# Row maxima taken bank by bank, and the patch copies and an image load shared out over other engines

## The diff under test

The wide maxima are one operation for each of the two banks, each of which waits only for its own bank; max_done counts three for a unit. The two copies of the image that is shifted in its columns move from VectorE to ScalarE. The second image's rows for img_up are loaded by GpSimd's queue, ahead of gamma and beta, and no longer by ScalarE's. On VectorE the copy of the identity (ident_r) moves behind the patch copies. The scores stage of TensorE waits bank by bank where a tensor still holds scores.

```diff
--- before.py
+++ after.py
@@ -199,7 +199,8 @@
             return w, SMALL[w].index(what)
 
 
-        img_in, up_in, zero_in = sem("img_in"), sem("up_in"), sem("zero_in")
+        img_in, zero_in = sem("img_in"), sem("zero_in")
+        up_in = [sem(f"up_in{b}") for b in range(B)]
         first_in = sem("first_in")
         pad_done = sem("pad_done")
         patches_done = sem("patches_done")
@@ -323,6 +324,14 @@
                     d = d.rearrange("d (e n) -> d e n", e=blocks)
                 queue.dma_start(d, rows(slice(r0, r1))).then_inc(done, 16)
 
+        def load_upper(queue, b):
+            rows = x[b, :, SHIFT:IMG - SHIFT, :].rearrange("c (i r) w -> i c (r w)", r=PATCH)
+            queue.dma_start(img_up[B + b:B * G:B, :, :].rearrange("i (c r) w -> i c (r w)", c=C),
+                            rows).then_inc(up_in[b], 16)
+
+        def patch_view(k, j0=0):
+            return patches[:, j0:G, FK * k:FK * k + FK].rearrange("p j (r c) -> p j r c", c=PATCH)
+
         @block.sync
         def _(sp):
             x_rows = x.rearrange("b c (i r) w -> b i c (r w)", r=PATCH)
@@ -382,6 +391,7 @@
                 pool.wait_ge(pool_step, step[0])
 
 
+            load_upper(pool, 1)
             for n, vec in enumerate((tok_gamma, tok_beta)):
                 pool.dma_start(gb_rows[n:n + 1, :], vec.rearrange("(a n) -> a n", a=1)).then_inc(gb_in, 16)
             link(nc.gpsimd.memset(ident[:], 0.0))
@@ -465,13 +475,17 @@
 
         @block.scalar
         def _(act):
-            for b in range(B):
-
-                rows = x[b, :, SHIFT:IMG - SHIFT, :].rearrange("c (i r) w -> i c (r w)", r=PATCH)
-                act.dma_start(img_up[B + b:B * G:B, :, :].rearrange("i (c r) w -> i c (r w)", c=C),
-                              rows).then_inc(up_in, 16)
+            load_upper(act, 0)
             act.wait_ge(warm_set, 1)
             nc.scalar.activation(first_act[:], warm[:, 0:1], ACT.Identity)
+            act.wait_ge(img_in, 16 * B)
+            nc.scalar.activation(
+                patch_view(2, 1),
+                img[:, :, SHIFT:IMG - SHIFT].rearrange("p r (j c) -> p j r c", c=PATCH),
+                ACT.Copy).then_inc(patches_done, 1)
+            act.wait_ge(pad_done, 1)
+            nc.scalar.activation(patch_view(2)[:, 0, :, SHIFT:PATCH], img[:, :, 0:SHIFT],
+                                 ACT.Copy).then_inc(patches_done, 1)
             act.wait_ge(patches_done, 4)
             regroup(act, 1)
 
@@ -659,26 +673,19 @@
             nc.vector.memset(minus_mean[:], -1.0 / F).then_inc(mean_set, 1)
             nc.vector.memset(ones[:], 1.0).then_inc(mean_set, 1)
             nc.vector.memset(tok_bias[:], 0.0).then_inc(tokw_zero, 1)
-            dve.wait_ge(idents, 1)
-            nc.vector.tensor_copy(ident_r[:], ident[:]).then_inc(idents, 1)
-
-            def patch_view(k, j0=0):
-                return patches[:, j0:G, FK * k:FK * k + FK].rearrange("p j (r c) -> p j r c", c=PATCH)
 
             dve.wait_ge(img_in, 16 * B)
             nc.vector.tensor_copy(patch_view(0), img[:].rearrange("p r (j c) -> p j r c", c=PATCH))\
                 .then_inc(patches_done, 1)
-            nc.vector.tensor_copy(
-                patch_view(2, 1),
-                img[:, :, SHIFT:IMG - SHIFT].rearrange("p r (j c) -> p j r c", c=PATCH)).then_inc(patches_done, 1)
-            dve.wait_ge(pad_done, 1)
-            nc.vector.tensor_copy(patch_view(2)[:, 0, :, SHIFT:PATCH], img[:, :, 0:SHIFT]).then_inc(patches_done, 1)
-            dve.wait_ge(up_in, 16 * B)
+            dve.wait_ge(up_in[0], 16)
+            dve.wait_ge(up_in[1], 16)
             dve.wait_ge(first_in, 16)
             dve.wait_ge(zero_in, 1)
             nc.vector.tensor_copy(patch_view(1), img_up[:].rearrange("p r (j c) -> p j r c", c=PATCH))\
                 .then_inc(patches_done, 1)
 
+            dve.wait_ge(idents, 1)
+            nc.vector.tensor_copy(ident_r[:], ident[:]).then_inc(idents, 1)
             dve.wait_ge(gb_in, 16 * 2)
             nc.vector.tensor_copy(gb_planes[:].rearrange("a (c q) -> a c q", c=F // 16),
                                   gb_rows[:].rearrange("a (q c) -> a c q", c=F // 16)).then_inc(gb_ordered, 1)
@@ -742,10 +749,11 @@
             def wide_maxima(u):
 
                 a, _ = big_use(("scores", u))
-                dve.wait_ge(wide_scores, 2 * u + 2)
-                nc.vector.tensor_reduce(neg_max[:, u % 2, 1, :],
-                                        big[a][:, 0:2 * 512].rearrange("p (g k) -> p g k", g=HG),
-                                        AX.X, ALU.max, negate=True).then_inc(max_done, 1)
+                for i in range(2):
+                    dve.wait_ge(wide_scores, 2 * u + i + 1)
+                    nc.vector.tensor_reduce(neg_max[:, u % 2, 1, 2 * i:2 * i + 2],
+                                            big[a][:, 512 * i:512 * i + 512].rearrange("p (g k) -> p g k", g=2),
+                                            AX.X, ALU.max, negate=True).then_inc(max_done, 1)
 
             def narrow_maxima(u):
                 a, m = big_use(("scores", u))
@@ -760,7 +768,7 @@
                     w, n = small_use(("max_t", u - 2))
                     dve.wait_ge(small_full[w], n + 1)
                 p = u % 2
-                dve.wait_ge(max_done, 2 * u + 2)
+                dve.wait_ge(max_done, 3 * u + 3)
                 whole = neg_max[:, p, :, :].rearrange("p i (o n) -> p i o n", o=2)
                 high, low = (max_parts[:, p, :, :, :, c].rearrange("p i n o -> p i o n") for c in range(2))
                 link(nc.vector.tensor_copy(high, whole))
@@ -925,7 +933,7 @@
                     "tok_t": (ft_done, n + 1), "tok": (h_in, n + 1),
                     "x2_t": (xf_done, n + 1 if n < TPB else NT),
                     "qkv": (lo_done, 2 * n + 2), "turn": (turned[0], n + 1),
-                    "scores": (max_done, 2 * n + 2), "max_t": (maxt_done, 2 * n + 2),
+                    "scores": (max_done, 3 * n + 3), "max_t": (maxt_done, 2 * n + 2),
                     "expo": (exp_done, n + 1), "pv": (pv_read, n + 1),
                     "proj": (h_out, n + 1),
                     "x3_t": (xlo_done, 2 * (n + 1)), "route": (logit_in, n + 1),
@@ -1005,17 +1013,15 @@
 
                 a, m = big_use(("scores", u))
                 held = BIG[2 * (m - 1) + a] if m else None
-                if held and held[0] == "scores":
-                    pe.wait_ge(max_done, 2 * held[1] + 1)
-                else:
+                if not (held and held[0] == "scores"):
                     big_ready(("scores", u))
                 b, g = u // NG, u % NG
                 areas = [(big[a][:, 0:512].rearrange("p (g k) -> p g k", g=2), S, P),
                          (big[a][:, 512:1024].rearrange("p (g k) -> p g k", g=2), S, P),
                          (big[a][:, 1024:1536].rearrange("p (g k) -> p g k", g=HG), P, 0)]
-                for area, width, q0 in areas:
-                    if held and held[0] == "scores" and width == P:
-                        pe.wait_ge(max_done, 2 * held[1] + 2)
+                for n, (area, width, q0) in enumerate(areas):
+                    if held and held[0] == "scores":
+                        pe.wait_ge(max_done, 3 * held[1] + n + 1)
                     mm(area[:, :, width - P:width], ident_b[:],
                        later[:].unsqueeze(1).to_broadcast([P, 512 // width, P]), skip_group_check=True)
                 pe.wait_ge(turned[g], TPB * (b + 1))
```

## What the kernel has to compute

```python
xp = jnp.pad(x, ((0, 0), (0, 0), (s, s), (s, s)))            # s = 2
x_up = xp[..., :-2 * s, s:-s]
x_left = xp[..., s:-s, :-2 * s]
out = jnp.concatenate([x, x_up, x_left], axis=1)             # then 4 x 4 patches -> (B, 256, 144)
out = (out - mu) * rsqrt(var + 1e-05) * ln_gamma + ln_beta
h = out @ W + b                                              # (B, 256, 192)

scores = jnp.einsum('bqhd,bkhd->bhqk', q, k) / scale         # q, k, v from layernorm(h)
attn = softmax(where(causal, scores, -inf))
h = h + jnp.einsum('bhqk,bkhd->bqhd', attn, v) @ W_proj + b_proj

idx = argmax(router(layernorm(h)))                           # one of 4 experts for each token
h = h + expert[idx](layernorm(h)) + layernorm(h)
```

## The kernel as it stood

| what | value |
|---|---|
| time, median of 3 runs | 83.51 us (83.28 to 83.55) |
| the profiled execution's own time | 83.2 us |
| span of the profiled execution | 81.1 us |
| granted TensorE clock, mean | 1.0 |
| TensorE matmuls busy | 74.5 us (92%) |
| VectorE busy | 51.3 us (63%) |
| ScalarE busy | 39.5 us (49%) |
| GpSimd busy | 23.8 us (29%) |
| chain that ended last | PE 60%, DVE 15%, ACT 13%, issue 6%, POOL 3% |
| img, from issue to landing (2 DMAs, the first issued at 0.81 us) | 2.4 us |
| gb_rows, from issue to landing (2 DMAs) | 2.3 and 2.0 us |
| ScalarE's table load, its first work | 3.25 to 4.53 us |
| regroup DMAs issued from | 5.46 us |
| eight score matmuls of unit 0 (three banks) | 20.74 to 21.67 us |

### Its profile

How to read it: one execution, slowest core, us unless ns; L and a number is a source line. 1 busy time by engine, 2 the same in 40 slices (tenths; PEclk the granted TensorE clock), 3 DMA queues, 4 the chain that set the end, 5 groups by cost and what they waited for, 6 DMA issues and landing times.

```text
span 81.1 us, 1611 instructions
## 1 busy us (share of the span) xinstructions
PE 74.5 (92%) x574; PEld 57.8 (71%) x574; DVE 51.3 (63%) x155; ACT 39.5 (49%) x66; POOL 23.8 (29%) x51
## 2 busy tenths in 40 slices
PE   3968999999989999999999899998999999999970
PEld 1324987889658587699655766576779889998960
DVE  4693969479699916862668999817885744431110
ACT  0338341479908395589940548797600704006100
POOL 4788682300900036006050003096600052000000
PEclk9999999999999999999999999999999999999999
DMA  0333889000570000000000000000000001100011
GB/s 0 73 78 80 237 219 208 10 4 3 142 219 11 2 7 0 8 0 0 0 0 0 4 0 0 8 0 0 0 8 0 0 0 49 49 0 0 0 49 49
DMA packets 4580, 3.08 MB, mean 38 GB/s; under 512 B 1027, under 2 KB 4377, under 8 KB 4574
## 3 DMA queue, kind: packets, MB, share of 16 engines
q1 hardware_dynamic: 4190, 2.82, 13.4%
q10 hardware_dynamic: 256, 0.17, 0.8%
q0 software_dynamic: 128, 0.00, 0.1%
HBM read 2.29 MB, written 0.39 MB: 33 GB/s over the span
## 4 chain that ended last, share of the span: by engine, by line
PE 60%; DVE 15%; ACT 13%; issue 6%; POOL 3%; POOLq 0%; DVEq 0%; ACTq 0%
PE small L954 27%; PE big L954 25%; PE big L991 4%; ACT qk_t L568 4%; DVE neg_max L746 3%; ACT probs L578 3%; POOL gb_rows L386 2%; DVE neg_max L753 2%; ACT hidden L585 1%; ACT qk_t L559 1%; DVE xt L716 1%; DVE h L865 1%; ACT tokw_scaled L485 1%; PE small L964 1%; DVE stats L869 1%
## 5 line engine op out<-in xcount | busy, mean ns | idle before, releaser
L436 POOL TENSOR_SCALAR_AFFINE_SELECT probs<-probs 128x512 f32<-128x512 f32 x12 | 7.3, 633 | 16.7 <-ACT probs L578 16.7
L954 PEld LDWEIGHTS big<-qk_t 64*128 64x128 f32 x96 | 9.5, 185 | 3.4 <-issue 2.4
L954 PE MATMUL big<-qk_t 64*128 64x128 f32 (+1 forms) x96 | 11.5, 306 | 0.2
L427 POOL TENSOR_TENSOR rstd<-var_eps,minus_half 128x1 f32<-128x1 f32 (+1 forms) x8 | 5.1, 641 | 21.4 <-DVE var_eps L699 21.4
L578 ACT ACTIVATE probs<-big 128x1536 f32<-128x1536 f32 x6 | 8.7, 1450 | 3.1 <-PE big L954 2.6
L568 ACT ACTIVATE qk_t<-small 2x512 fp32r<-2x512 f32 x12 | 7.0, 583 | 5.6 <-PE small L1042 5.5
L954 PE MATMUL big<-warm 128*128 128x512 bf16 x26 | 8.3, 441 | 1.3 <-DVE warm L653 1.3
L954 PE MATMUL small<-w_sb,hidden 128*128 128x192 f32 x48 | 8.6, 331 | 0.3
L746 DVE TENSOR_REDUCE neg_max<-big 128x4 f32<-128x1024 f32 x6 | 7.3, 1216 | 2.2 <-PE big L954 2.1
L585 ACT ACTIVATE hidden<-big 128x512 f32<-128x512 f32 x6 | 3.1, 598 | 10.6 <-PE big L954 10.6
L954 PEld LDWEIGHTS small<-w_sb,hidden 128*128 128x128 f32 x48 | 7.7, 190 | 0.6 <-ACT hidden L585 0.6
(11 more groups left out here) (152 smaller groups left out, 140.9 us busy)
## 6 DMA issues: line engine op xcount, KB each, us to landing
w_sb<-in_L_ffn_w_dram SPq DMA_DIRECT2D x1, 576.0 KB, 4.5
w_sb<-in_L_ffn_w_dram SPq DMA_DIRECT2D x1, 384.0 KB, 4.6
w_sb<-in_L_ffn_w_dram SPq DMA_DIRECT2D x2, 192.0 KB, 5.0
out_dram<-result SPq DMA_DIRECT2D x4, 96.0 KB, 1.6
qkvw<-in_L_attn_W_attn_dram SPq DMA_DIRECT2D x1, 288.0 KB
tokens<-patches SPq DMA_DIRECT2D x3, 72.0 KB
qkvw<-in_L_attn_W_attn_dram SPq DMA_DIRECT2D x1, 144.0 KB
img<-in_x_dram SPq DMA_DIRECT2D x2, 48.0 KB, 2.4
```

Of the source, the lines that this page charges most:

```text
L427: nc.gpsimd.tensor_tensor(rstd[:, t0:t1], var_eps[:, t0:t1], minus_half[:, 0:t1 - t0], ALU.pow).then_inc(rstd_done, 1)
L436: nc.gpsimd.affine_select(out=blk, in_=blk, compare_op=ALU.is_ge, fill=0.0, base=0, pattern=[[0, HG], [1, P]], channel_multiplier=-1)\
L954: return nc.tensor.matmul(o, l, r, start=start, stop=stop, **k)
```

## Forecast, written ahead of the run

VectorE was taken as the limit at the start, and its maxima in units 0 and 3 as on attention's chain; 83.51 - 0.3 (start) - 0.25 (maxima) gives about 82.95 us, range 82.3 to 83.7.

## On the chip

Faster: a run takes 0.54% less time than it did.

The kernel after takes 83.08 us, the kernel before 83.55 us (medians of 23 runs each); the ratio is 0.9946 with a 95% interval of 0.9932 to 0.9961. That is 0.45 us of 83.5 (0.33 to 0.57 us): faster by 0.5%. The prediction, 82.95 us and faster, holds. Some executions of either kernel take more than 1.5% longer than the fastest, most of them at a lower granted clock; every ratio and interval in this document leaves them out.

A forecast was written before the change was run, and what follows sets the result against it.

The forecast's parts named there:

- the mechanism of the maxima: Attention: the first bank is complete about 0.24 us sooner, so where VectorE waits the narrow operation starts about 0.15 us sooner.
- the shares of the two parts: Whole kernel: the start gives 0.3 us and the maxima 0.25 us.
- units 0 and 3 give 0.25 us together: Attention, VectorE's maxima: the two units where they wait for the scores gain 0.25 us in sum.
- the split costs 0.05 to 0.1 us, off the chain: Attention units where VectorE doesn't wait: two operations of about 0.63 us replace one of 1.22, costing 0.05 to 0.1 us.
- The start was forecast at 0.3 us: Kernel start: patches complete near 4.7 us, gb_planes starts 0.4 us earlier, GpSimd gives part back; 0.3 us counted.
- copy the images into patches from 3.5 us: Kernel start, VectorE: copies begin about 3.5 us and patches are complete near 4.7 instead of 5.43 us.
- the only gate of the weights' chain: Kernel start: gb_planes starts near 4.95 instead of 5.36 us, taking 0.4 us off the weight chain.
- ScalarE's table load: Kernel start: with one load less in ScalarE's queue, its table load begins near 2.0 us.
- the load of 45 rows: Kernel start: the new load costs GpSimd's queue about 0.7 us; gamma and beta land near 4.8 us.
- GpSimd's first power: Kernel start: the delay uses 0.7 of 0.79 us of idle, so it starts only about 0.1 us earlier than 9.41.
- The feared case: Start: load occupies GpSimd's queue 1.5 us or more, first power passes 10 us, time near 83.9 us; slower had chance 0.18.

The follow-up runs named there:

- second profile: The kernel after, unchanged, run and traced again at full clock on the same chip as the other experiments, against the kernel before: ratio 0.9926 (0.9901 to 0.9951).

## Review

### Why the prediction was right

The forecast was 82.95 us, 0.56 us faster; measured were 83.08 us against 83.55, a ratio of 0.9946 (0.9932 to 0.9961), or 0.45 us. The direction, the range (82.3 to 83.7) and the mechanism of the maxima held; the shares of the two parts were the other way round.

**The main cause is that VectorE starts the row maxima when the first PSUM bank of scores is complete, not when both are.** From the transposes of the second normalised tile to the first router matmul the kernel before takes 40.99 us, and so does the kernel with only the start changed; all that have the maxima bank by bank take 40.62 to 40.64 us. That is 0.35 to 0.37 us of the 0.45. With the maxima alone the kernel had a ratio of 0.9959 (0.9926 to 0.9993) to the one before. With both operations made to wait for both banks the stretch took 41.24 us, so over all units the earlier start is worth 0.60 us and the longer pair (1.29 us against 1.22) takes 0.25 back.

**The maxima were forecast at 0.25 us, from units 0 and 3.** In each of six units TensorE writes masked scores into three banks; VectorE's wide maxima read two of them and its narrow maxima the third, and TensorE then transposes these maxima. The forecast took units 0 and 3 as those where VectorE waits for the scores. Unit 0 is as forecast: the narrow operation is 0.15 us nearer to the scores, and the transposes of the maxima 0.16 us. The step that failed is "units 0 and 3 give 0.25 us together": they give 0.31 us, and unit 5 adds some 0.05. Unit 3's own transposes do not move against its masks (4.41 us before, 4.40 after), because TensorE has the scores of unit 4 ahead of them; the gain passes by VectorE's context work behind the maxima to the output projection, which comes 0.16 us sooner after the masks (5.05 against 5.21 us). From the transposes of the second tile to this projection it is 30.80 us before and 30.49 in the second profile of the kernel after. And unit 5 waits for its scores too, which the forecast had left out as a unit where VectorE doesn't wait. Before and in the second profile of the kernel after (timelines, VectorE in unit 5):

```profile
49.42 0.17 DVE L699 TENSOR_SCALAR var_eps<-mv 128x2 f32<-128x2 f32 x1
...
49.67 1.22 DVE L746 TENSOR_REDUCE neg_max<-big 128x4 f32<-128x1024 f32 x1
```

```profile
49.10 0.17 DVE L706 TENSOR_SCALAR var_eps<-mv 128x2 f32<-128x2 f32 x1
49.18 1.28 DVE L754 TENSOR_REDUCE neg_max<-big 128x2 f32<-128x512 f32 x2
```

The maxima start 0.08 us behind the start of the operation ahead of them instead of 0.25. The hole of 0.17 us was too short for the row to name a wait. But little of it reaches the path: ahead of unit 5's transposes TensorE has five multiplications of zeros, from whose start (50.99 us before, 50.61 in the second profile) the transposes come 1.14 us later before and 1.08 in all five traces with each operation on its own bank. Rows of one to five such multiplications last 0.39 to 1.25 us, about 0.215 each more, so that five take 1.08 (an estimate): TensorE now goes straight from its zeros to the transposes, and unit 5 can give no more than these 0.06 us.

In unit 4, where VectorE doesn't wait, the split costs: from the start of its wide maxima to the last of the operations that prepare the transposes (max_parts) VectorE takes 2.65 us before (47.80 - 45.15) and 2.72 after (47.49 - 44.77). The transposes follow at the same distance in both. Before and after (second profile):

```profile
47.80 0.17 DVE L767 TENSOR_TENSOR max_parts<-neg_max,max_parts 128x8 fp32r<-128x8 f32 x1
...
48.13 0.40 PE L1042 MATMUL small<-ident_r,max_parts 128*66 128x128 f32 x4
```

```profile
47.49 0.17 DVE L775 TENSOR_TENSOR max_parts<-neg_max,max_parts 128x8 fp32r<-128x8 f32 x1
...
47.81 0.41 PE L1048 MATMUL small<-ident_r,max_parts 128*66 128x128 f32 x4 [0.43 <-DVE max_parts L775]
```

The wait that the last row names is not new: the multiplication of zeros ahead of it has a weight load at 47.31 us but no row of its own in this trace, and the kernel with only the start changed has such a wait (0.36 us) with the old maxima. At these transposes the lead that the maxima give over the kernel before is down from 0.31 to 0.25 us. At TensorE's zeros in unit 5, which follow scores that wait for ScalarE, it is 0.31 again (from the second tile's transposes 36.42 us before, 36.11 after). So "the split costs 0.05 to 0.1 us, off the chain" held in unit 4: since TensorE has nothing to spare behind its zeros in unit 5, those 0.06 us reach the router by 0.02 us at most, an estimate from the same rows. The sum is 0.31 for units 0 and 3 and 0.06 for unit 5, less 0.02 between unit 5 and the router: 0.35 us in the second profile.

**The start was forecast at 0.3 us; it gives less, and how much is open.** With the start alone the ratio was 0.9973 (0.9931 to 1.0016). The total of 0.45 us (0.33 to 0.57) less 0.36 leaves 0.09 us, between nothing and 0.21. In the traces the second tile's transposes begin at 14.57 and 14.92 us with the old start and at 14.26, 14.50, 14.60 and 14.71 with the new one, a difference of the means of 0.23 us with overlap.

Two terms were wrong. The forecast let VectorE copy the images into patches from 3.5 us; in the five traces where VectorE waits for the images its first copy began at 3.74 to 4.08 us, and in the kernel after it had sat idle for 0.76 and 0.90 us by then. The second of the two image loads is issued only near 1.6 us. With the old start, in the kernel with the maxima alone, the images landed at 3.95 us too (1.63 + 2.32, from its chain), just behind ident_r, the copy of the identity, so that there was hardly anything to gain by moving that copy alone.

The forecast also held gb_planes, VectorE's reordering of gamma and beta, to be the only gate of the weights' chain; in three of the four traces with the new start gb_planes was complete between 5.57 and 5.69 us while TensorE's eleven opening multiplications of zeros ran until 5.93 to 6.13 us, and the chain that ended last runs through these zeros in all three. The transposes of gb_planes, which came 0.14 us behind it before, came 0.17, 0.37 and 0.39 us behind it there: the zeros took up to 0.25 us of the start's gain in one execution and next to nothing in another.

What was right: ScalarE's table load at 2.37 us (2.0 forecast), the load of 45 rows taking 0.83 us of GpSimd's queue (0.7), and GpSimd's first power 0.22 us earlier (0.1). The feared case, a queue busy for 1.5 us or more, did not come.

**Moving the load to GpSimd's queue is what lets ScalarE help.** With the load put back behind the other in ScalarE's queue, the table load began at 3.26 us, the second load landed at 4.88 us, and the regroup DMAs, which turn patches into tokens, went out at 5.62 us against 5.08 to 5.27 with the load moved. With the copy of the identity ahead of the patch copies they went out at 5.54 us. That either slip would cost time in the end is argued from these starts; the times don't settle it.

### What to carry to other kernels

An operation that reads several PSUM banks has to wait for the last of them. Where its engine sits idle for that, split it by bank and give each part its own wait; here 0.22 us of earlier start stood against 0.07 us of longer pair in units 0 and 3. Where the engine doesn't wait, the split is a cost. In unit 4 other engines' work hid it; with both operations waiting for both banks nothing hid it, and the kernel lost 0.25 us up to the router. So follow the lead unit by unit on every engine, not on one, and look for short holes that no row names. A wait that appears in one trace only can be the missing row of the instruction ahead of it: compare the distance to the operation that it is said to wait for.

Before taking work off an engine at the start of a kernel, find the next gate: here the landing of the images and TensorE's own opening zeros took over from the chain that was shortened.

When a gain is below the spread of the runs, compare stretches between two marks of the trace: they repeated to 0.02 us while the times of whole runs differed by 0.7.

### What the runs showed of the hardware

The eleven multiplications of zeros at the start (128 x 512 each) took 3.87 us in the trace before and 4.60 in another with the old start; with the new start they took 4.26, 4.67, 4.77 and 4.87, and 3.90 and 4.30 in the two variants of it. The profile gives a granted clock of 1.0 in all of them, but the weight loads between them are 0.43 us apart up to 3.8 us in the trace before and up to 5.1 us in the four with the longest opening. 512 columns in 0.43 us are 1.2 GHz, the lower level. In the trace before, the three loads from 4.10 us on lie within 0.53 us, so that the clock had risen to the upper level. TensorE had done nothing ahead of the opening in any trace. So the clock rose at least 1 us later in some executions than in others. Since a multiplication takes about 0.43 us at the lower level and 0.215 at the upper, the 1.00 us between the shortest and the longest opening are four to five of them at the lower level instead of the upper, and the rise came about 2 us later in the longest (an estimate from these rows). The end of the opening, and with it the moment at which work behind it can begin, moved by 1 us; between the two traces of the kernel after it moved by 0.41. The Trainium skill, "TensorE: Matmul & The Clock Gate", section "Wait — 56ns, not 53.3ns?", gives 426.7 ns from start to start for 512 columns while cold and 215.7 ns warm; the 0.43 us agree.

VectorE read the first bank from 20.96 us on while TensorE's score matmuls ran into the other banks until 21.35 us (20.42 + 0.93), and the pair took 1.29 us, the same as where both operations waited for both banks. The Trainium skill, "PSUM — Partial Sum Buffer", section "PSUM bank collisions raise a hardware error", asks to guard PSUM by bank and quadrant, with the bank alone as the simple version, and the finer waits go by bank; the traces agree that a matmul into another bank doesn't hold the reader up.

The landing of the images, by the copies that waited for it, lay between 3.94 and 4.08 us in four executions with the second image's load on GpSimd's queue and at 3.74 in one without (issued from 0.8 us on in each); the chain of the kernel with the maxima alone, also without, has 3.95. These 0.34 us are more than the 0.23 us that the start gave alone. How much of them is spread and how much the load on a third queue, no run separates.
